# Attention over text and image keys: sums of the exponents first, their logs fed back as rows of the scores matmul

### Which function is being tuned?

```python
q = _split_heads(hidden_states @ w_q, HEADS)
k = _split_heads(text @ w_k, HEADS)
v = _split_heads(text @ w_v, HEADS)
out_text = _merge_heads(_sdpa(q, k, v))            # softmax over 120 keys
k_ip = _split_heads(ip_h @ w_k_ip, HEADS)
v_ip = _split_heads(ip_h @ w_v_ip, HEADS)
out_ip = _merge_heads(_sdpa(q, k_ip, v_ip, mask=mask_ip))   # softmax over 8 keys, masked
out = out_text + IP_SCALE * out_ip
out = out @ w_out + b_out + residual
```

### Which lines change?

The matmul of the scores with the queries in the partitions now takes the stacked parts (high, low, high of the query, and five mask rows) as its stationary operand, 16 small matmuls per unit (`lse_scores`), and it gives exact scores of all 128 keys. From these the sums of the exponents are taken at once: in two of four row blocks by ScalarE with an accumulated sum, in the other two by a subtraction on VectorE, one exponent of both blocks on ScalarE and a sum on VectorE; for the image keys by GpSimd. Minus the maximum and minus the log of the sum (mantissa by ScalarE's Ln, binary exponent by integer operations) become four rows of the contraction of `score`, so that its exponents are probabilities already, of text and image keys in one block of 128. One set of matmuls with the stacked values then gives the attention; the matmuls with ones, the image values' matmul, three of four transposes, the reciprocal and the scaling are gone. VectorE splits the input tiles in place of ScalarE, the residual is loaded a second time, and the output projection is spread over the groups. The diff, cut to its core:

```diff
 F32R = mybir.dt.float32r
+I32 = mybir.dt.int32
 ALU = mybir.AluOpType
 ACT = mybir.ActivationFunctionType
 AX_X = mybir.AxisListType.X
@@ -44,11 +26,14 @@
 CK = C // P
...
+                    now, turned_unit = (t, g), earlier(t, g, 2)
+                    if runs(t - 2, 0):
+                        store(t - 2, g)
+                    if switch:
+                        load_kst(b, t, g)
+                        load_v(b, t, g)
+                    if g == 1 and runs(t, 0) and has_next(t):
+                        for k in range(G):
+                            load_x(t + 1, k)
+                    if runs(*now):
+                        column = snap(sp, t * W)
+                        wait(sp, score_mm, 2 * (G * (t - 1) + g + 1))
+                        sp.dma_start(stack[3 * DH:SCORED, g, :, :].bitcast(F32),
+                                     mask_d[:, bass.ds(column, W)].unsqueeze(1).to_broadcast([MASKS, J, W])
+                                     ).then_inc(q_stacked[g], 16)
+                    tr, mr = (t - 2, g + 2) if g < 3 else (t - 1, g - 3)
+                    if runs(tr, mr):
+                        load_res(tr, mr)
+                    if runs(*now):
+                        half = (p + g) % 2
+                        sp.wait_ge(q_hi_done, G * t + g + 1)
+                        for i in (0, 2):
+                            sp.dma_start(stack[i * DH:(i + 1) * DH, g, :, :].bitcast(F32), q_hi[:, half, :].bitcast(F32)
                                          ).then_inc(q_stacked[g], 16)
...
+            def lse_scores(t, g, rt):
+                u = G * t + g
                 if rt == 0:
-                    pe.wait_ge(q_hi_done, G * t + g + 1)
-                    pe.wait_ge(q_lo_done, G * t + g + 1)
-                    for part, groups in enumerate(PARTS):
-                        if g == groups.start or g == 0 and isinstance(t, int) and t == 0:
-                            pe.wait_ge(kb_loaded[part], 16 * (KB_DMAS * (batches(t) - 1) + KB_FIRST[part]))
-                wait(pe, bound_read, RT * (G * t + g) + rt - 1)
-                bank, rows = a_bank[rt % 2], slice(rt * P, (rt + 1) * P)
-                bank_ip = bank[:, :].rearrange("p (j n) -> p j n", j=J)[:, :, TEXT:]
-                kb_ip = kb[:, g, :].rearrange("p (j n) -> p j n", j=J)[:, :, TEXT:]
-                nc.tensor.matmul(bank[:, :], q_hi[:, g % 2, rows], kb[:, g, :], start=True, stop=False)
-                nc.tensor.matmul(bank_ip, q_hi[:, g % 2, rows], kb_lo[:, g, :], start=False, stop=False)
-                nc.tensor.matmul(bank_ip, q_lo[:, g % 2, rows], kb_ip,
-                                 start=False, stop=True).then_inc(bound_mm, 1)
+                    pe.wait_ge(q_stacked[g], Q_DMAS * 16 * (t + 1))
+                    pe.wait_ge(kst_loaded[g], KST_DMAS * 16 * batches(t))
+                    wait(pe, lse_read, RT * u - 1)
+                elif rt == 1:
+                    wait(pe, summed_exp, 2 * u)
+                elif rt == 2:
+                    pe.wait_ge(lse_read, RT * u + 1)
+                else:
+                    pe.wait_ge(summed_exp, 2 * u + 1)
+                for j in range(J):
+                    last = nc.tensor.matmul(l_bank[rt % 2][:, j * KEYS:(j + 1) * KEYS],
+                                            stack[0:SCORED, g, j, rt * P:(rt + 1) * P], kst[0:SCORED, j, g, :],
+                                            start=True, stop=True)
+                last.then_inc(lse_mm, 1)
             def score(t, g, pair):
                 if pair == 0:
-                    pe.wait_ge(q_stacked[g], 3 * 16 * (t + 1))
                     pe.wait_ge(m_stacked[g], 16 * (t + 1))
-                    for part, groups in enumerate(PARTS):
-                        if g == groups.start or g == 0 and isinstance(t, int) and t == 0:
-                            pe.wait_ge(kst_loaded[part], 16 * (KST_DMAS[part] * (batches(t) - 1) + KST_FIRST[part]))
                 wait(pe, exp_done, 2 * (G * t + g) + pair)
                 for i in range(2):
                     j = 2 * pair + i
-                    last = nc.tensor.matmul(s_bank[0:TEXT, i, :], kst[:, j, g, :], stack[0:STACK, g, j, :],
+                    last = nc.tensor.matmul(s_bank[:, i, :], kst[:, j, g, :], stack[:, g, j, :],
                                             start=True, stop=True)
                 last.then_inc(score_mm, 1)
             def values(t, g):
                 u = G * t + g
-                if g == 0:
-                    pe.wait_ge(v_loaded, 16 * V_DMAS * batches(t))
+                pe.wait_ge(v_loaded[g], 16 * batches(t))
                 pe.wait_ge(exp_done, 2 * u + 2)
-                wait(pe, scaled_done, u)
-                wait(pe, att_done, u)
+                wait(pe, att_lo_done, u)
                 for j in range(J):
                     h = J * g + j
-                    nc.tensor.matmul(pv_bank[j * DH:(j + 1) * DH, :], v_sb[:, h * DH:(h + 1) * DH],
-                                     probs[:, j, :], start=True, stop=True)
-                for j in range(J):
-                    last = nc.tensor.matmul(l_bank[j * DH:(j + 1) * DH, :], ones[:, :], probs[:, j, :],
-                                            start=True, stop=True)
+                    last = nc.tensor.matmul(pv_bank[j * DH:(j + 1) * DH, :], v_now[:, h * DH:(h + 1) * DH],
+                                            probs[:, j, :], start=True, stop=True)
                 last.then_inc(pv_mm, 1)
...
-            def ip_values(t, g):
-                pe.wait_ge(sums_read, G * t + g + 1)
-                pe.wait_ge(rows_copied, G * t + g + 3)
-                if g == 0:
-                    pe.wait_ge(vst_loaded, 16 * VST_DMAS * batches(t))
-                nc.tensor.matmul(l_bank[:, :], vst[:, g, :], by_row[0:IPROWS, :], start=True, stop=True
-                                 ).then_inc(ipv_mm, 1)
...
             def turn(t, g):
                 u = G * t + g
-                if runs(*earlier(t, g, 1)):
-                    pe.wait_ge(bound_read, RT * u)
-                if runs(*earlier(t, g, 3)):
-                    pe.wait_ge(ip_p_done, u - 2)
-                else:
-                    pe.wait_ge(cleared, CLEARED)
-                wait(pe, rows_copied, u - 1)
-                if g == 3:
-                    wait(pe, out_done, G * t)
-                for rt in range(RT):
-                    last = nc.tensor.transpose(t_bank[0:TURNED, rt * P:(rt + 1) * P], by_query[:, rt, :],
-                                               idn[:, :])
-                last.then_inc(turned, 1)
...
+            def iteration(t, p):
+                for g in range(G):
+                    now, a, b, s = (t, g), earlier(t, g, 1), earlier(t, g, 2), earlier(t, g, 4)
+                    o = out_unit(t, g)
+                    half = p if g < G - 1 else 1 - p
+                    if runs(*s):
+                        score(*s, 0)
+                    for k in range(3):
+                        project(*now, k)
+                    if runs(*s):
+                        score(*s, 1)
+                    if runs(*a):
+                        lse_scores(*a, 0)
+                    for k in range(3, G):
+                        project(*now, k)
+                    if runs(*s):
+                        values(*s)
+                    if runs(*a):
+                        lse_scores(*a, 1)
+                    if runs(*o):
+                        output(*o, half, range(3))
+                    if runs(*a):
+                        lse_scores(*a, 2)
+                    if runs(*b):
+                        turn(*b)
+                    if runs(*o):
+                        output(*o, half, range(3, G))
+                    if runs(*a):
+                        lse_scores(*a, 3)
...
+            def exps_and_sums(t, g, rt, q):
+                u = G * t + g
+                act.wait_ge(lse_read, RT * u + rt + 1)
+                for j in range(J):
+                    text = l_bank[rt % 2][:, j * KEYS:j * KEYS + TEXT]
+                    last = nc.scalar.activation(text, text, ACT.Exp, bias=low[:, q, 0, j, rt:rt + 1],
+                                                accum_out=sums[:, q, 0, j, rt:rt + 1])
+                last.then_inc(summed_exp, 1)
+            def exps_shifted(t, g):
+                u = G * t + g
+                act.wait_ge(lse_read, RT * u + 3)
+                nc.scalar.activation(shifted[:, :, :, :], shifted[:, :, :, :], ACT.Exp).then_inc(shifted_exp, 1)
+            def ip_exps(t, g):
+                act.wait_ge(ip_sub_done, G * t + g + 1)
+                wait(act, ip_summed, G * t + g)
+                nc.scalar.activation(ip_e[:, :, :, :], ip_s[:, :, :, :], ACT.Exp).then_inc(ip_exp_done, 1)
+            def logs(t, g):
+                u = G * t + g
+                act.wait_ge(mant_done, 2 * (u + 1))
+                wait(act, shift_done, u)
+                nc.scalar.activation(log_m[:, :], mant[:, :], ACT.Ln).then_inc(log_done, 1)
...
```

(162 more changed lines are left out.)

800 lines of the change are left out of this document (286 added, 514 removed).

### What did one profiled run look like?

One profiled execution on the slowest core, in us unless ns is written; L12 is line 12 of the kernel. 1 busy time (PEld: TensorE's weight loads), 2 busy tenths in 40 slices (PEclk: granted clock), 3 DMA queues, 4 the chain that ended last, 5 costly groups with the idle time before them and its releaser, 6 DMA issues.

```text
span 1100.3 us, 19480 instructions
## 1 busy us (share of the span) xinstructions
PE 1073.3 (98%) x5643; PEld 768.2 (70%) x5643; DVE 669.9 (61%) x1516; ACT 459.1 (42%) x744; POOL 337.6 (31%) x483
## 2 busy tenths in 40 slices
PE   8997999999999999999999999999999999999997
PEld 3555677777767777777767777677767777677765
DVE  1525684848576584848576584838567584848563
ACT  0232452526254452526254452526254452526242
POOL 0000432415152432415152432415152332515121
PEclk9998999999999999999999999999999999999999
DMA  9749654665659654665659664665659664665521
GB/s 350 276 149 132 121 88 125 96 140 81 125 94 128 145 87 124 94 139 82 125 93 129 145 88 124 92 139 82 123 96 129 145 89 124 89 143 80 101 49 48
DMA packets 84042, 132.30 MB, mean 120 GB/s; under 512 B 22072, under 2 KB 24888, under 8 KB 83768
## 3 DMA queue, kind: packets, MB, share of 16 engines
q1 hardware_dynamic: 84024, 132.09, 61.3%
HBM read 43.49 MB, written 24.99 MB: 62 GB/s over the span
## 4 chain that ended last, share of the span: by engine, by line
PE 84%; SPq 3%; DMA 3%; DVE 1%; issue 1%; ACT 1%; ACTq 0%; DVEq 0%
PE q_bank L615 9%; PE q_bank L616 8%; PE q_bank L617 8%; PE a_bank L637 7%; PE pv_bank L668 7%; PE s_bank L654 6%; PE l_bank L671 6%; PE t_bank L715 5%; PE t_bank L717 5%; PE t_bank L716 5%; PE t_bank L696 4%; PE q_bank L717 3%; PE q_bank L715 3%; PE q_bank L716 3%; PE a_bank L639 3%; DMA stack<-by_row 2%
## 5 line engine op out<-in xcount | busy, mean ns | idle before, releaser
L918 DVE TENSOR_REDUCE by_query<-a_bank 128x4 f32<-128x480 f32 x320 | 208.2, 651 | 26.9 <-PE a_bank L639 26.7
L820 ACT ACTIVATE probs<-s_bank 120x1024 f32<-120x1024 f32 x160 | 163.3, 1021 | 124.5 <-PE s_bank L654 124.5
L853 ACT ACTIVATE rough<-l_bank 128x512 f32<-128x512 f32 x80 | 47.8, 598 | 350.7 <-PE l_bank L671 350.6
L615 PE MATMUL q_bank<-x_lo,wq_hi 128*128 128x512 f32 x395 | 171.0, 433 | 2.8 <-DVE x_lo L1009 2.8
L616 PE MATMUL q_bank<-x_hi,wq_lo 128*128 128x512 f32 x395 | 157.2, 398 | 0.0
L617 PE MATMUL q_bank<-x_hi,wq_hi 128*128 128x512 f32 x395 | 156.3, 396 | 0.0
L1033 POOL TENSOR_TENSOR by_query<-ip_n,one 128x128 fp32r<-128x128 f32 x80 | 32.6, 408 | 350.5 <-PE t_bank L696 350.5
L637 PE MATMUL a_bank<-kb,q_hi 128*128 128x512 f32 x320 | 132.7, 421 | 1.2 <-DVE ip_s L922 0.8
L1040 POOL TENSOR_TENSOR att_lo<-att,att_hi 128x512 fp32r<-128x512 f32 x80 | 102.7, 1284 | 72.7 <-ACT att_hi L835 72.7
L941 DVE TENSOR_TENSOR att<-l_bank,rough 128x512 f32<-128x512 f32 x80 | 55.4, 692 | 104.8 <-ACT rough L855 104.8
L654 PE MATMUL s_bank<-stack,kst 97*120 97x512 f32 x320 | 107.6, 417 | 8.9 <-DMA stack<-by_row 7.7
(11 more groups left out here) (121 smaller groups left out, 1892.0 us busy)
## 6 DMA issues: line engine op xcount, KB each, us to landing
stack<-q_hi SPq DMA_DIRECT2D x160, 256.0 KB, 5.9
x_sb<-xT SPq DMA_DIRECT2D x80, 256.0 KB, 2.8
stack<-q_lo SPq DMA_DIRECT2D x80, 256.0 KB, 5.1
outT<-out_sb SPq DMA_DIRECT2D x80, 256.0 KB, 2.0
w_a<-wk SPq DMA_DIRECT2D x8, 320.0 KB, 6.2
w_c<-wv SPq DMA_DIRECT2D x1, 2560.0 KB, 13.9
w_b<-wkip SPq DMA_DIRECT2D x1, 2560.0 KB, 17.3
w_a<-wvip SPq DMA_DIRECT2D x1, 2560.0 KB, 9.2
```

The source lines that it names most:

```text
L615: nc.tensor.matmul(bank[:, :], wq_hi[:, k, cols], x_lo[:, k, :], start=k == 0, stop=False)
L820: nc.scalar.activation(probs[:, 2 * pair:2 * pair + 2, :], s_bank[0:TEXT, :, :], ACT.Exp, scale=SCALE).then_inc(exp_done, 1)
L918: nc.vector.tensor_reduce(by_query[:, rt, IPROWS:TURNED], scores[:, :, 0:TEXT], AX_X, ALU.max, negate=True)
```

### What were the times without the change?

| what | before |
|---|---|
| median of 3 runs (lowest, highest) | 1102.23 us (1102.11, 1102.68) |
| the profiled execution, span of its records | 1100.3 us |
| TensorE busy | 1073.3 us, 98% |
| VectorE busy | 669.9 us, 61% |
| ScalarE busy | 459.1 us, 42% |
| GpSimd busy | 337.6 us, 31% |
| first projection matmul starts | 82.72 us |
| VectorE maximum over a bank of scores, 128x480 from PSUM (L918) | 0.651 us each |
| ScalarE exponent of 128 elements, of 512 (L861, L855) | 0.300 us, 0.632 us |
| DMA queue | 132.09 MB, 61.3% of 16 engines' span |

### What happened to the run time?

The edit saved 2.6% of the run time.

The changed kernel takes 1,073.14 us (median of 4 runs, 1,066.09 to 1,082.04) beside 1,102.45 us for the kernel before (4 runs, 1,102.11 to 1,103.92). The ratio is 0.9735, with an interval of 0.9682 to 0.9787: faster by 2.6%, where 8.4% was forecast. The profiled execution of the changed kernel is its 1,066.09 us run, with a span of 1,064.3 us.

What follows compares the result with a forecast made beforehand. TensorE, busy 98% of the span, was taken to bound the kernel: 3.17 us out and about 1.8 us in per unit, net 1.37 us, 110 us over 80 units, less some 18 us waiting, gave 1,010 us, between 970 and 1,070.

Steps and rivals of the forecast that it cites:

- The price of a unit: In each of 80 units on TensorE: 3.17 us taken out, about 1.8 us added, net 1.37 us, 110 us in all.
- 16 small matmuls at 0.11 us: Added per unit on TensorE: 128 columns each, priced by back-to-back weight loads, about 1.8 us.
- The fear that 128 columns might run at a quarter of the rate: Small matmuls on TensorE at 0.21 us each, adding 1.6 us per unit, ending near 1,130 us; slower in all 0.09.
- The other slow case: Second input load: transfers 9 to 10 us, units wait for stacks, 13 us each, about 1,135 us; slower in all 0.09.
- 18 us of waiting: Over the 16 tiles: some 18 us allowed, with VectorE's input split adding about three us in a tile's last group.
- this should just hold: Stacked queries, needed one group after projection, land 5.9 us after issue, in time except while the pipeline fills.
- the 9 us of other work: On TensorE, between one projection's end and the next unit's first small matmuls: some 9 us of other work.

### Why was the prediction wrong in its size?

The direction was right, and the kernel is faster because TensorE, which bounds it, does less in each of the 80 units (four heads on 512 queries). The forecast of 92 us was three times too large: 29 us were measured (1,102.45 to 1,073.14 us).

The price of a unit was right. The forecast took 3.17 us out of a unit (the bounding passes, the matmuls with ones, the image values' matmul and three transposes) and put in 16 small matmuls at 0.11 us, the distance of back-to-back weight loads: a net of 1.37 us. Measured, a unit fell from 12.36 to 10.98 us, by 1.38 us, and the 16 small matmuls take 1.69 us in place of the 1.8 forecast. The fear that 128 columns might run at a quarter of the rate is gone with that. The other slow case, units of 13 us because of slower transfers, did not come about; its 1,135 us do not come out of its own terms either, since 2 us more than its 11 us unit, 160 us in all, would end at some 1,150 to 1,170 us.

The step that failed is the product of this gain with all 80 units, less 18 us of waiting. The saving is earned only where TensorE sets the length of a unit, and the waits that the changed kernel brought were mis-sized and sought in the wrong places. By the profiled executions, 14 of the 16 tiles could earn it, 94.4 us (61.95 us per tile before, 55.2 undisturbed after); 34.7 us of that were lost again (20.5 with TensorE idle, and 14.2 in which the same matmuls took longer at a lower granted clock); and the two ends, which the sum had credited with another 13 us, became 23.7 us longer. 94.4 - 34.7 - 23.7 is the 36.0 us by which the two spans differ.

The largest single disturbance is the jump back of the two-tile loops. The loops of TensorE, VectorE, ScalarE and GpSimd now hold two tiles in their body. With them written out the kernel took 1,054.8 us, 18.4 us less, and the five units at the jumps, which had taken 13.6 to 15.2 us, fell to 11.3. In the changed kernel VectorE and ScalarE stood 2.5 to 3.5 us at each of the five jumps, with no releaser shown, and the instruction queues carried 96 packets in place of 18. The kernel before, whose loop bodies were one tile, has no such rows in the loops of these two engines. That it is the longer body which makes the jump dear is argued from this comparison; no run varied the length alone. The Trainium skill, Runtime: NRT & Kernel Launch, section Instruction fetch mechanics, says that instructions are fetched ahead in sequence only, in blocks of 16 KiB into a store of two blocks on most engines and a larger one on TensorE, and that a jump to a target outside the blocks at hand stalls until its block has come. The runs agree in the place: the stalls stand at the jumps and are gone without them. The packets do not tell the two apart, since the loops written out carried 94 of them and no such stall. The price, 2.5 to 3.5 us per jump, the page does not state, and how long a body may be before this begins, no run here shows. The forecast had looked at the loops for their order only, and not at how long they had become.

The second disturbance is the change of batch. Without the loads of keys and values of the later batches the kernel took 1,057.7 us, 15.4 us less, and with both disturbances gone 1,041.1 us, 32.0 us less. The forecast had named the stacked queries, needed one unit after their projection in place of three, as the strongest way to a slower kernel, and said that this should just hold. It holds in the undisturbed units: the 9 us of other work that it counted on are there (8.9 us from 504.71 to 513.63), and with both disturbances gone hardly a wait for the stack is left. What it missed is that the keys and values of a new batch go over the same queue: at the three changes of batch TensorE waited 2.1 to 5.6 us for the stack. The 18 us that the forecast allowed were meant for the split of the input in each tile's last group, and that costs only some 0.3 us per tile (one unit in five takes 11.30 us in place of 10.96).

The ends are the rest. The windows of the kernel before and of the changed one, from the first projection to the values of unit 5 and from the values of unit 75 to the end (the first two columns behind the window are its length and TensorE's busy time):

```profile
82.72:181.81 99.09, 88.64 (x444) 65.36 (x444) 58.61 (x134) 34.69 (x58) 23.27 (x35) 0.93 0.73 123
1049.15:1100.30 51.15, 42.87 (x236) 27.85 (x235) 26.64 (x53) 20.45 (x32) 12.54 (x20) 0.98 0.19 47
```

```profile
86.45:193.17 106.72, 79.10 (x353) 57.48 (x353) 64.32 (x153) 54.24 (x185) 23.92 (x60) 0.84 0.73 114
1000.81:1064.30 63.49, 49.08 (x238) 34.58 (x237) 22.61 (x50) 20.68 (x56) 4.59 (x17) 0.96 0.34 92
```

TensorE was idle for 27.6 us in place of 10.5 at the start, and for 14.4 in place of 8.3 at the end. The first values' matmuls came at 137.4 us in place of 115.5. Of these 21.9 us, 3.7 are the later first projection, and one unit of 11 us is due to the order of the steps: the values of a unit now follow its projection by four units, in the kernel before by three. While the pipeline fills there is no output projection, so TensorE has 3.5 us less work per unit, but the units stay 11 us long. With 120 unused matmuls added there, 28 us of TensorE, the kernel took 1,073.7 us, so the work on TensorE does not set their length. Nor does its clock, where it was granted in full: from 141 to 152 us TensorE was idle for 3.0 us, and the unit took 11 us all the same.

A lower clock may still lengthen the start. Four later profiles have the same first two tiles, but for a loop's form or a wait moved: in these the granted clock from 86.5 to 193.2 us was 0.74 to 0.77 in place of 0.84, and the values of unit 5 came at 197.7 to 200.3 us in place of 193.2. A fifth, with 0.84, had them at 193.5. No run set the clock, so which caused which stays open. One unit of the filling, by the timeline of the changed kernel:

```profile
148.34 0.60 ACT L762 ACTIVATE q_hi<-q_bank 128x512 fp32r<-128x512 f32 x1 [1.94 <-PE q_bank L542]
...
148.96 0.69 DVE L867 TENSOR_TENSOR q_lo<-q_bank,q_hi 128x512 fp32r<-128x512 f32 x1
...
150.22 0.61 SPq L501 DMA_DIRECT2D stack<-q_lo  x1
...
152.24 0.67 PE L563 MATMUL l_bank<-kst,stack 101*128 101x128 f32 x4 [1.77 <-ACT l_bank L735]
...
157.24 0.66 PE L563 MATMUL l_bank<-kst,stack 101*128 101x128 f32 x4 [1.24 <-DMA stack<-q_lo]
```

From the split of the projected queries at 148.34 to the small matmuls that need them at 157.24 pass 8.9 us, 7.0 of them behind the issue of the last transfer. In an undisturbed unit of the middle the same way takes 8.9 us too, without a wait of TensorE:

```profile
504.71 0.60 ACT L762 ACTIVATE q_hi<-q_bank 128x512 fp32r<-128x512 f32 x1 [0.90 <-PE q_bank L542]
...
513.63 0.56 PE L563 MATMUL l_bank<-kst,stack 101*128 101x128 f32 x4
```

So the 8.9 us alone do not make this chain the limit. In the filling unit TensorE waits 1.24 us for the stacked queries, and 1.77 us for ScalarE's sums of exponents. Over the whole filling the waits for these sums come to 13.7 us (8 of them), those for the stack to 6.8 us in the first unit and 5.1 us behind it. Which of the two sets the length of these units stays open, since no run took one of them away. The work that TensorE could have done here is done at the end instead, where TensorE then has almost two tiles of output projection, 75 matmuls each, left. The end has a second loss, which was measured: the last five outputs share three slots with their residual, so that a store, a load and an addition follow one another. With the last residual taken from the input in place the kernel with the loops written out went from 1,054.8 to 1,046.0 us, 8.8 us less; in the profiled executions the way from the first of these additions to the end fell from 13.1 to 6.0 us. The forecast had no term for either end, though it said that the stack would not hold while the pipeline fills.

### What carries over to other kernels?

A saving per step counts only for the steps in which the engine that saves sets the pace; price the filling, the draining and the changes of batch apart, by the chain of one unit without the work that is not there yet. When a change makes a loop body longer, look at what the jump back costs: idle rows without a releaser, on two engines at every second tile, were 18 us here. When a consumer moves nearer to its producer, look at what else the queue carries now and then: here the same distance cost little or no wait inside a batch and 2.1 to 5.6 us at each change of batch. And a stall can cost more than its idle time: 14 of the 35 us lost in the middle were the same matmuls at a lower clock.

### What did the runs show of the hardware?

An activation with an accumulated sum has a second record on ScalarE, as these rows of the changed kernel's timeline show:

```profile
150.71 0.34 ACT L735 ACTIVATE l_bank<-l_bank,low 128x120 f32<-128x120 f32 x1 [0.75 <-DVE ip_s L826]
150.97 0.19 ACT L735 ACTIVATION_READ_ACCUMULATOR l_bank<-l_bank,low 128x1 f32 x1
151.06 0.32 ACT L735 ACTIVATE l_bank<-l_bank,low 128x120 f32<-128x120 f32 x1
```

From one to the next pass 0.35 us, for 120 elements per partition, and four follow one another before TensorE may go on.

The changed kernel's runs spread over 1.5% (1,066 to 1,082 us), those of the kernel before over 0.2%. The mean granted clock falls as the time rises: 0.970, 0.969, 0.958 and 0.951 at 1,066.1, 1,070.4, 1,075.9 and 1,082.0 us. The profiled run, with the longer idle stretches, has 0.970 beside the 0.993 of the kernel before.
